# First-layer attention by head pairs in 64-row tiles, with half-height transposes in both layers

**Profiler page.** One profiled execution on the slowest core, in us unless ns is written; L12 is line 12 of the kernel. 1 busy time (PEld: TensorE's weight loads), 2 busy tenths in 40 slices (PEclk: granted clock), 3 DMA queues, 4 the chain that ended last, 5 costly groups with the idle time before them and its releaser, 6 DMA issues.

```text
span 955.3 us, 13855 instructions; the slowest of 8 cores (922.0 to 955.3 us)
## 1 busy us (share of the span) xinstructions
PE 804.7 (84%) x5220; PEld 592.6 (62%) x5220; DVE 482.9 (51%) x1088; ACT 391.5 (41%) x908; POOL 216.1 (23%) x334
## 2 busy tenths in 40 slices
PE   2999999999987778889996877897669999878967
PEld 1787688766754446546774444596327887636954
DVE  1336334347456463546665874445697352564331
ACT  1454463244333232156650444343245554224411
POOL 0422121111141000470003620121254220132100
PEclk9999997779998698999999899899799999767875
DMA  8500000000000000000000000000000000000000
GB/s 223 188 2 1 1 1 1 1 1 0 1 1 1 0 1 1 0 1 2 1 2 1 1 0 2 1 1 1 0 1 1 1 1 1 1 0 12 1 1 11
DMA packets 5423, 11.20 MB, mean 12 GB/s; under 512 B 813, under 2 KB 3245, under 8 KB 5102
## 3 DMA queue, kind: packets, MB, share of 16 engines
q1 hardware_dynamic: 5358, 10.32, 3.7%
HBM read 9.79 MB, written 0.52 MB: 11 GB/s over the span
## 4 chain that ended last, share of the span: by engine, by line
PE 69%; DVE 16%; POOL 5%; ACT 5%; issue 3%; DMA 1%; SPq 0%; POOLq 0%; ACTq 0%; DVEq 0%
PE ps L514 13%; PE ps L487 12%; PE ps L498 6%; PE ps L539 5%; PE ps L576 5%; PE ps L553 4%; PE ps L629 4%; DVE s_turn L1224 3%; ACT s_probs L848 3%; POOL s_o L1020 2%; PE ps L615 2%; POOL s_probs L1020 2%; PE ps L488 2%; PE ps L786 2%; PE ps L599 2%
## 5 line engine op out<-in xcount | busy, mean ns | idle before, releaser
L514 PEld LDWEIGHTS ps<-s_v,s_turn 128*128 128x128 f32 x1088 | 145.2, 207 | 41.8 <-issue 30.1
L1135 DVE TENSOR_REDUCE s_nm<-ps 128x2 f32<-128x384 f32 (+4 forms) x144 | 88.3, 615 | 160.4 <-PE ps L488 160.2
L514 PE MATMUL ps<-s_v,s_turn 128*128 128x33 f32 (+1 forms) x1088 | 154.2, 288 | 13.2 <-DVE s_hT L1157 7.0
L818 ACT COPY s_turn<-ps 128x512 f32<-128x512 f32 (+1 forms) x144 | 80.9, 562 | 198.5 <-PE ps L498 198.2
L487 PE MATMUL ps<-s_k,s_blank 128*128 128x192 f32 (+4 forms) x512 | 156.5, 411 | 5.7 <-POOL s_blank L980 4.8
L980 POOL TENSOR_TENSOR s_blank<-s_q,cols 128x256 f32<-128x256 f32 x128 | 79.8, 634 | 233.3 <-PE ps L488 210.3
L831 ACT ACTIVATE s_probs<-ps,s_nm 128x192 f32<-128x192 f32 (+4 forms) x256 | 108.0, 472 | 19.2 <-DVE s_nm L1135 18.6
L487 PEld LDWEIGHTS ps<-s_k,s_blank 128*128 128x128 f32 x512 | 84.5, 205 | 21.6 <-issue 5.6
L498 PE MATMUL ps<-ident,s_probs 128*128 128x128 f32 x544 | 91.9, 292 | 0.0
L1189 DVE TENSOR_REDUCE s_nm<-ps 128x1 f32<-128x512 f32 (+3 forms) x128 | 55.3, 485 | 61.7 <-PE ps L543 61.7
L848 ACT ACTIVATE s_probs<-ps,s_nm 128x512 f32<-128x512 f32 (+3 forms) x128 | 66.3, 532 | 32.3 <-DVE s_nm L1189 32.3
(11 more groups left out here) (167 smaller groups left out, 1115.1 us busy)
## 6 DMA issues: line engine op xcount, KB each, us to landing
w1qkv<-in_w1qkv_dram SPq DMA_DIRECT2D x1, 1536.0 KB, 10.7
wqkv<-in_wqkv_dram SPq DMA_DIRECT2D x1, 1536.0 KB, 15.1
s_o<-in_wmod_dram SPq DMA_DIRECT2D x2, 384.0 KB, 5.7
gw<-in_gw_dram SPq DMA_DIRECT2D x1, 682.0 KB, 17.6
s_x<-in_x_dram SPq DMA_DIRECT2D x2, 256.0 KB, 8.1
fw<-in_fw_dram SPq DMA_DIRECT2D x2, 256.0 KB
w1out<-in_w1out_dram SPq DMA_DIRECT2D x1, 512.0 KB, 11.9
xpos<-in_xpos_dram SPq DMA_DIRECT2D x1, 512.0 KB, 15.8
```

The costliest lines, as they stand in the source:

```text
L514: ins = pe.matmul(st.bank(3)[:, to:to + w], st.turn[:, i % TURN_SLOTS, b * P:(b + 1) * P], v[:, kt, c // A.parts, :], start=(b == 0 or blo ...
L818: act.copy(st.turn[:, t % TURN_SLOTS, 0:n], st.bank(2)[:, 0:n]).then_inc(st.copied.sem, 1)
L1135: dve.tensor_reduce(st.nm[:, col:col + m], st.bank(i % 2)[:, 0:m * n].rearrange("p (m n) -> p m n", n=n), AX.X, ALU.max, negate=True).then ...
```

**Old kernel.**

| | before |
|---|---|
| median of three runs | 959.12 us (957.12 to 959.37) |
| the profiled execution | 957.12 us, span 955.3 us on the slowest core |
| span of the 8 cores | 922.0 to 955.3 us |
| TensorE busy | 804.7 us, 84% |
| VectorE, ScalarE, GpSimd busy | 482.9, 391.5, 216.1 us |
| chain that ended last | TensorE 69%, VectorE 16%, GpSimd 5%, ScalarE 5% |
| first-layer products with V | first at 39.8 us, last between 270 and 280 us |

**Task.**

```python
# layer 0: differential attention, 8 heads, parts of 16, values of 32
A1 = causal(Q1 @ K1.T / 4); A2 = causal(Q2 @ K2.T / 4)      # (b, 8, 512, 512) each
attn = softmax(A1) - lam * softmax(A2)                      # lam: one number for each head
O = attn @ V                                                # (b, 8, 512, 32)
O = O / sqrt(mean(O * O, -1) + 1e-5) * rms_scale * 0.2
x = x + ga * (O @ W_o)
# ... feed-forward with a picked column for each block ...
# layer 1: causal attention with rotary positions, 16 heads of 64
o = softmax(causal(q @ k.T / 8)) @ v
x = x + ga * (o @ W_out)
# ... then two layers of local attention (8 heads, window 64) and a gated feed-forward
```

**Modification.** The first layer's attention uses the pair form: a pair is the two parts of one head (rows 64 e and on), with the query tile blanked so that 16 of 64 rows stay (`parts4`); 24 cells a stream. Two heads share one group of the output bank; the bank is copied, transposed back to rows of tokens, scaled with the inverse sums, and the parts are joined by GpSimd. In both layers a transpose is done in two halves of 64 rows; the upper halves go to the bank `k % 2`, the lower to bank 2, and the scores of the next cell are in banks 0 and 1. Transposed blocks are copied by ScalarE (bank `k % 2`) and VectorE (bank 2), after both heads of the pair have been turned.

```diff
-FULL0 = Shape(2, False, 2 * DH0)
-PAIR1 = Pairs(HEADS // 2)
+PAIR0 = Pairs(HEADS, 2, 2 * DH0, 3)
+PAIR1 = Pairs(HEADS // 2, 1, DH1, 2)
-ROUNDS = [FULL0, PAIR1, PAIR1, LOCAL, LOCAL]
+ROUNDS = [PAIR0, PAIR1, PAIR1, LOCAL, LOCAL]
...
-    steps = ... + attention_steps(FULL0)
+    steps = ... + pair_steps(PAIR0)
...
         def pe_pair_scores(pe, st, A, r, k):
-            pair, first = A.cells[k][0], 2 * k
-            if k >= 2:
-                pe.wait_ge(st.copied1.sem, st.copied1.at(k - 1, r))
+            pair, kind = A.cells[k]
+            tile = pair // 4 if A is PAIR0 else pair
+            to_q = 2 + pair % 2 if A is PAIR0 else pair
             if k >= 1:
                 pe.wait_ge(st.copied.sem, st.copied.at(k, r))
+            if k >= A.shut and A.last(k - A.shut):
+                pe.wait_ge(st.x_read.sem, st.x_read.at(A.group(k - A.shut) + 1, r))
+            if A is PAIR0 and kind == 0:
+                pe.wait_ge(st.blanked.sem, st.blanked.at(pair + 1, r))
...
-                    pe.matmul(st.bank((first + e) % 3)[:, at:at + n], st.q[half, pair, ...], st.k[half, pair, 0:n], ...)
+                    pe.matmul(st.bank((k + e) % 2)[:, at:at + n], st.q[half, to_q, ...], st.k[half, tile, 0:n], ...)
...
         def pe_pair_turn(pe, st, A, r, k):
+            blocks = A.blocks(k)
+            if k >= 1:
+                pe.wait_ge(st.copied1.sem, st.copied1.at(k, r))
             for e in range(2):
                 pe.wait_ge(st.exped.sem, st.exped.at(2 * k + e + 1, r))
-                for _, at, _ in A.blocks(k):
-                    to = at + 2 * P * e if A.last(k) else at
-                    ins = pe.transpose(st.bank((2 * k + (0 if A.last(k) else e)) % 3)[:, to:to + P], st.probs[:, 2 * (k % 2) + e, at:at + P], ident[:, :])
-                if e or not A.last(k):
-                    ins.then_inc(st.turned_p.sem, 1)
+                for b, (_, at, _) in enumerate(blocks):
+                    to = 64 * (len(blocks) * e + b)
+                    for h in range(2):
+                        half, bank = slice(64 * h, 64 * h + 64), 2 if h else k % 2
+                        ins = pe.transpose(st.bank(bank)[:, to:to + 64], st.probs[half, 2 * (k % 2) + e, at:at + P], ident[half, half])
+                        if e and b == len(blocks) - 1:
+                            ins.then_inc(st.turned_p.sem, 1)
...
         def pe_pair_mix(pe, st, A, r, k):
...
+                    part = st.turn[:, 2 * (k % 2):2 * (k % 2) + 2, to:to + 64]
+                    if A is PAIR0:
+                        rows, v = 64 * e + 32 * (pair % 2), st.v0[:, kt, pair // 4 * 4 + 2 * e + pair // 2 % 2, :]
+                    else:
+                        rows, v = 64 * e, st.v1[:, kt, 2 * pair + e, 0:DH1]
+                    ins = pe.matmul(st.bank(3)[rows:rows + A.out, qt * P:(qt + 1) * P], v, part, start=(kt == 0), stop=(kt == qt))
...
         def pe_pair_attention(pe, st, A, r):
+            for k in range(A.steps):
+                if A.valid(k - 1):
                     pe_pair_turn(pe, st, A, r, k - 1)
+                if A.last(k - A.shut):
+                    pe_pair_back(pe, st, A, r, k)
+                if A.valid(k - MIX_AFTER):
+                    pe_pair_mix(pe, st, A, r, k - MIX_AFTER)
+                if A.valid(k):
                     pe_pair_scores(pe, st, A, r, k)
                 yield "att"
```

More of the change, by code:

```diff
@@ L56 @@
 TURN_LAG, MIX_LAG, END_LAG = 2, 4, 5
-PAIR_LAG = 2
+MIX_AFTER = 2
 BEHIND = 65.0
@@ L176, with __init__ @@
 class Pairs:
-    def __init__(self, pairs):
-        self.pairs = pairs
+    def __init__(self, pairs, per, out, shut):
+        self.pairs, self.per, self.out, self.shut = pairs, per, out, shut
+        self.groups = pairs // per
         self.kinds = [[(3, 0)], [(2, 0), (0, 3 * P)], [(1, 0)]]
         self.cells = [(p, kind) for p in range(pairs) for kind in range(3)]
+        self.steps = len(self.cells) + shut
     def items(self, i):
@@ L190, in blocks, with valid, group @@
         return [(qt, at + P * kt, kt) for qt, at, _ in self.items(i) for kt in range(qt + 1)]
+    def valid(self, i):
+        return 0 <= i < len(self.cells)
     def last(self, i):
-        return self.cells[i][1] == 2
-FULL0 = Shape(2, False, 2 * DH0)
-PAIR1 = Pairs(HEADS // 2)
+        return self.valid(i) and (i + 1) % (3 * self.per) == 0
+    def group(self, i):
+        return i // (3 * self.per)
+PAIR0 = Pairs(HEADS, 2, 2 * DH0, 3)
+PAIR1 = Pairs(HEADS // 2, 1, DH1, 2)
 LOCAL = Shape(1, True, DHW)
-ROUNDS = [FULL0, PAIR1, PAIR1, LOCAL, LOCAL]
+ROUNDS = [PAIR0, PAIR1, PAIR1, LOCAL, LOCAL]
 def attention_steps(A, weight=1.0):
@@ L208, in pair_steps @@
 def pair_steps(A):
-    return [("att", 2.6)] * len(A.cells) + [("att", 0.8)] * PAIR_LAG
+    return [("att", 2.6)] * len(A.cells) + [("att", 0.8)] * A.shut
 def proj_steps(local):
@@ L324, in __init__ @@
                 self.spread = self.blank[:, 0:2, :, :].rearrange("p s e n -> p (s e n)")
-                self.parts = self.hT[:, :].rearrange("p (u d) -> p u d", u=2)
+                self.kept, self.parts = (self.blank[:, 2 * i:2 * i + 2, :, :].rearrange("p s e n -> p (s e n)") for i in range(2))
+                self.inv = self.rr[:, :, :].rearrange("p u (t e s) -> p (u t) e s", e=2, s=2)
                 self.oT = self.q
@@ L330, in __init__ @@
                 self.gel, self.hid = self.q[:, 0:NC, :], self.k[:, 0:NC, :]
-                pairs = [0 if A is PAIR1 else len(A.pairs) for A in ROUNDS]
+                paired = lambda here, other: [here(A) if A in (PAIR0, PAIR1) else other(A) for A in ROUNDS]
                 cells = [len(A.cells) for A in ROUNDS]
-                banks = [len(A.cells) * (2 if A is PAIR1 else 1) for A in ROUNDS]
+                banks = paired(lambda A: 2 * len(A.cells), lambda A: len(A.cells))
+                groups = paired(lambda A: A.groups, lambda A: 0)
                 self.x_loaded = signal(n("x_loaded"), 16)
@@ L359, in __init__ @@
                 self.normed = signal(n("normed"), 8, 8)
-                self.blanked = signal(n("blanked"), *pairs)
+                self.blanked = signal(n("blanked"), *[0 if A is PAIR1 else A.pairs if A is PAIR0 else len(A.pairs) for A in ROUNDS])
                 self.scores = signal(n("scores"), *banks)
@@ L538, in pe_pair_scores @@
                     half = slice(64 * e, 64 * e + 64)
-                    pe.matmul(st.bank((first + e) % 3)[:, at:at + n], st.q[half, pair, qt * P:(qt + 1) * P], st.k[half, pair, 0:n], start=True, stop=False)
+                    pe.matmul(st.bank((k + e) % 2)[:, at:at + n], st.q[half, to_q, qt * P:(qt + 1) * P], st.k[half, tile, 0:n], start=True, stop=False)
                 for h in range(2):
@@ L542, in pe_pair_scores @@
                         half, to = slice(64 * e, 64 * e + 64), at + n - P + WIN * h
-                        ins = pe.matmul(st.bank((first + e) % 3)[:, to:to + WIN], picks[h][half, :], steps[h][half, :], start=False, stop=(h == 1))
+                        ins = pe.matmul(st.bank((k + e) % 2)[:, to:to + WIN], picks[h][half, :], steps[h][half, :], start=False, stop=(h == 1))
                         if h and qt == A.items(k)[-1][0]:
@@ L562, in pe_pair_spread @@
-            ins.then_inc(st.turned_p.sem, 1)
+                ins = pe.transpose(st.bank(j % 2)[:, qt * P:(qt + 1) * P], src[:, qt * P:(qt + 1) * P], ident[:, :])
+            ins.then_inc(st.turned_x.sem, 1)
         def pe_pair_mix(pe, st, A, r, k):
-            pair = A.cells[k][0]
+            pair, kind = A.cells[k]
             pe.wait_ge(st.copied.sem, st.copied.at(k + 1, r))
[L568 to L572, removed]
@@ L573, in pe_pair_mix @@
-            for qt, at, kt in A.blocks(k):
-                for e in range(2):
-                    part = st.turn[:, 2 * (k % 2), at + 2 * P * e:at + 2 * P * e + P] if A.last(k) else st.turn[:, 2 * (k % 2) + e, at:at + P]
-                    ins = pe.matmul(st.bank(3)[64 * e:64 * e + 64, qt * P:(qt + 1) * P], st.v1[:, kt, 2 * pair + e, 0:DH1], part, start=(kt == 0), stop=(kt == qt))
+            pe.wait_ge(st.copied1.sem, st.copied1.at(k + 1, r))
+            if A.group(k) and k % (3 * A.per) == 0:
+                pe.wait_ge(st.o_read.sem, st.o_read.at(A.group(k), r))
@@ L680, in pe_stream @@
             pe.wait_ge(s_masks, 2)
-            yield from pe_attention(pe, st, FULL0, 0, st.v0)
+            yield from pe_pair_attention(pe, st, PAIR0, 0)
             yield "rms"
@@ L685, in pe_stream @@
             pe.wait_ge(s_wo0, 2)
-            yield from pe_flip_out(pe, st, FULL0, 0, wo0)
+            yield from pe_flip_out(pe, st, PAIR0, 0, wo0)
             yield "norm"
@@ L835, in act_pair_attention @@
         def act_pair_attention(act, st, A, r):
-            for k in range(len(A.cells) + PAIR_LAG):
-                t = k - 1
-                if 0 <= t < len(A.cells):
+            for k in range(A.steps):
+                t, c = k - 1, k - A.shut
+                if A is PAIR0 and A.last(c):
+                    g = A.group(c)
```

(79 more changed lines are left out.)

120 lines of the change are left out of this document (58 added, 62 removed).

**Forecast.** The prediction took the serial chain of pair-form cells to bound both first-layer attention stages. From 959 us, +33 for the first stage, +3 for the second and -10 elsewhere gave 985 us, range 945 to 1015.

**Outcome.** New time over old: 1.099, so slower.

The changed kernel takes 1053.51 us (median of 13 runs, 1046.33 to 1069.53), the kernel before 965.34 us (13 runs, 952.72 to 996.54) beside it. The ratio is 1.099 with a 95% interval of 1.0933 to 1.1046: **slower by 10%**. Forecast were 985 us and a range of 945 to 1015.

A forecast was written before the change was run, and what follows sets the result against it.

The forecast's parts named there:

- Direction, and the chain as the reason: First-layer attention: pair-form cells form a serial chain of about 5 us each, so the kernel is slower, chance 0.72.
- The first stage, 125 us instead of 92, +33: First stream's first-layer attention: 24 cells of 5 us plus 5 for woven work, 125 us instead of 92, +33.
- The second stage, 144 to 168 us instead of 152, +3: Second stream's first-layer attention: 24 cells of 6 to 7 us, 144 to 168 us instead of 152, about +3.
- The clock, put at nothing: Whole kernel: the forecast's sum has no term for a changed clock.
- Second layer -6, the rest -4: Second layer: half-height transposes where both streams fill TensorE, -6 us; the rest of the kernel moves by -4.
- TensorE 60 to 75 us less busy, and 10 to 25 us for half-height transposes: Both streams: 60 to 75 us less TensorE time with 64-row score tiles, 10 to 25 us less for half-height transposes.
- The way to the other side: Second stage held by TensorE's work, 115 us, first stage's cells 4.3 us: about 935 us; faster was given 0.22.

**Why the kernel became slower, and where the forecast missed.**

**The main cause: in the pair form each first-layer cell waits for the one before, and the plan leaves that chain alone.** The scores of a cell are written to banks that the last cell's transposes are copied from. Scores, maxima, exponentials, transposes and products therefore follow one another, 4.6 us for a simple cell at 2.4 GHz (4.9 us where the clock fell near its end), of which TensorE idles 1.7. TensorE's waits for exponentials rose from 30.4 us in the kernel before to about 102 us. The old form ran its scores two cells ahead of its transposes and kept TensorE busy all through the stage. In the plan, too, the old first-layer attention is 77 units long, so that with a lag of 65 units the second stream's cells began before the first stream's had ended; the new one is 65 units long and the two no longer meet. It shows in one number that this is the cause: with the second stream 1.3 planned units behind instead of 65, so that two chains fill each other's gaps, the same change makes the kernel faster, 895 us against 929 us (one run each), and the waits fall to 11 us. With the row maxima left out of the chain, the two first-layer stages ended 37 us sooner, though VectorE is only half busy. Not tried: the pair form at 65 units with a bank of its own for the next cell's scores. The Trainium skill, Perfetto Trace Analysis, section Matmuls, says that independent groups of matmuls should go round through different PSUM banks, so that one is emptied while the next is computed. The trace agrees: here the two banks of the scores also take transposes in turn, and TensorE stands still for 1.74 of the 4.87 us of a simple cell.

**A good part of the size is the clock.** The granted clock was lower where TensorE had to wait, and by estimate more than half of what the forecast missed goes with it (below).

On one core of either kernel (spans 940.8 and 1017.1 us) the loss of 76 us falls in four places: 27 us in the first stage (the first stream's first-layer attention), 31 us in the second (the second stream's), 12 us between two norms of the second stream in which one stream runs the second layer's attention alone, and 7 us in the rest of the kernel behind that. The stretch between the two norms, first with the new second-layer form and the old first layer, then in the changed kernel (length, then busy us and count of PE, PEld, DVE, ACT, POOL, then the granted clock):

```profile
283.00:371.00 88.00, 63.68 (x538) 41.25 (x537) 44.75 (x93) 29.47 (x87) 3.78 (x8) 0.84 0.00 1
```

```profile
354.00:450.00 96.00, 72.30 (x525) 46.97 (x525) 44.70 (x93) 29.23 (x86) 2.99 (x6) 0.73 0.00 1
```

Step by step:

- *Direction, and the chain as the reason.* The forecast was slower, by a serial chain of about 5 us a cell. Both right.
- *The first stage, 125 us instead of 92, +33.* Measured, from the same start, 140 instead of 112, +27 (last join at 175.7 us against 148.4). The difference was near, by luck: both of its terms were too small. The old stage ends at 148 us and not at 128, as the second stream's first cells are woven in before the first has ended; and a group of three cells takes 17.2 us and not 15. At the higher clock 15 us would have been right: with one more unused product in each gap the clock was 0.95 instead of 0.80, three cells took 14.5 us, and the stage 122 us.
- *The second stage, 144 to 168 us instead of 152, +3.* Measured 160 instead of 129, +31. The forecast of the new length was right; the old length was too long by the 20 us that the first had been given too little. This wrong boundary cancels in the sum of the two stages, as the old times come to 244 by the forecast and 241 measured. The two together were forecast as +36 and came out as +58; those 22 us are nearly all new time, mostly the first stage's slower cells.
- *The clock, put at nothing. This is the step that failed.* All durations of the forecast were taken as they stood in the kernel before. In the two stages the granted clock fell from 0.97 and 0.87 to 0.80 and 0.82 (by fixed stretches, 40 to 170 and 170 to 330 us), and products that take 1.07 us at 2.4 GHz take 1.92 us at 1.2 GHz, on the chain. The Trainium skill, TensorE: Matmul & The Clock Gate, section HAM oscillation, describes kernels in which waits between bursts of products bring TensorE down to half its clock, so that each burst starts slow. The trace agrees in kind: 0.80 in the stage with its waits, 0.95 with the gaps filled. Filling them ended the first stage 18 us sooner with more work; the whole kernel did not gain (1038 against 1028 us, one run each), as its clock was lower in later code on some cores. By estimate from these readings the clock made up some 35 of the 76 us: up to 18 in the first stage, 9 between the two norms and 7 in the rest. Between runs it moved more: the changed kernel took 1053.51 us with all cores at 0.80 to 0.81 and 1027.88 us with all at 0.85 to 0.86.
- *Second layer -6, the rest -4.* Missed as well, +18 instead of -10 on these two cores. Where both streams run together, three cells of each take 17.3 us instead of 17.6, 1 us over the stage. Between the two norms the time grew from 84 to 97 us. This too goes with the clock more than with the new form: the new second-layer form with the old first layer took 88 us there at a clock of 0.84, the changed kernel 97 us at 0.73, and the kernel before 84 us at 0.88 and 87 us at 0.84 on two cores. A further 7 us came later, at a clock of 0.89 against 0.91. With the second layer's part alone the kernel took 1 to 12 us more than before, not 6 less.
- *TensorE 60 to 75 us less busy, and 10 to 25 us for half-height transposes.* The work did shrink: with both streams side by side TensorE is busy for 688.7 against 767.1 us, at a mean clock of 0.91 in both. In the change as made 16 us of it are left (770.0 against 786.2 us), because the clock fell. As TensorE waits in these stages, it did not shorten them. For the gain by half-height transposes no row of the kernel before had a price; with whole transposes in the same banks the kernel was 7% slower than before instead of 10%, on two chips, so they cost 15 to 26 us. They do not lengthen the chain: at 2.4 GHz a simple cell takes 4.64 us with half-height transposes and 4.65 us with whole ones. What they cost goes with the clock, 0.80 against 0.90 in the first stage.
- *The way to the other side, a second stage held by TensorE's work and down to 115 us.* It did not happen: the second stage took 160 us. Its terms also add up to 928 us, where 935 was written.

**What to carry to other kernels.**

Before an engine's work is made cheaper, ask what fills it while the new form waits: this change lost 10% where each chain ran alone and won 4% where two ran side by side (one run of each kernel). When buffers or banks are reused from one step to the next, add the whole loop, from reuse to reuse, and compare it with the busy time of the old form per step; and when stages of two streams overlap, take the old boundaries from the trace, for each stream, before any difference is formed. Durations read where an engine never waits hold for the clock that it had there: where the new form will make it wait, add the sum up at the lower clock too. A change of the cell's shape and of the lag between streams belong together.

**What was not expected of the hardware.**

- The busy share alone did not tell the clock. In the stage from 40 to 170 us TensorE was busy for 91.9 us at a clock of 0.80 with half-height transposes and for 89.3 us at 0.90 with whole ones.
- Two half-height transposes side by side cost 103 ns a block where both streams run together at a lag of 1.3 units (66.2 us busy for 1280 halves), against 164 ns for a whole one in the second layer before (52.5 us for 320).
- A lead of 16 us, gained by a busier TensorE with a higher clock in the first 330 us, was lost again after 560 us at a clock of 0.81 against 0.89, in code that is the same in both kernels. On another core of the same execution the clock there was 0.91 and the lead was kept. What ties the two was not found.
- Within one execution the same code took 87.9 us on one core and 98.3 us on another, between the same two norms, at clocks of 0.84 and 0.70 (the kernel without the first layer's row maxima).
